# Adding the second residual on VectorE from a token-major copy instead of on TensorE

### What does this kernel compute?

```python
def layer(x):                          # x: (2, 8192, 1024)
    # random features; xis, proj_matrix and input_weights are inputs
    def rfs(v):
        dot  = v @ (xis[:, None] * proj_matrix).T
        corr = 0.5 * (v * v).sum(-1, keepdims=True) * xis**2
        return exp(xis) * exp(dot - corr) / 32
    x = layernorm(x + rfs(x) @ rfs(input_weights).T)
    # gated FFN, hidden 3072, int8-range weights times 1/127
    h = silu(x @ w_gate.T / 127) * (x @ w_up.T / 127)
    return layernorm(x + h @ (w_down.T / 127))
```

### What does the change do?

The normalized block of phase A is now also stored token-major to a new DRAM tensor `x1t`, 256 KB for each block. In phase B a block is loaded from there two blocks ahead into one of two buffers in place of `ABROW` and `SROW`, and VectorE's copy out of PSUM becomes a `scalar_tensor_tensor` that adds it. The eight identity matmuls of each block of phase B are gone; those of phase A stay. Writers of `X1TOK` wait for the store of the block they overwrite. Beside this, the small constants made from `xis` are computed before the first squares of the input and not after them, and two waits of ScalarE on them go.

```diff
@@ build_nc
+    x1t_h = nc.dram_tensor("x1t", [T, D], BF16)
...
+        def xres_ap(i):
+            return bf(ABROW_O + (i % 2) * 1024, 1024)
...
+        em.wait("vector", "XR", XR_ALL)
         em.inc("vector", "VE", lambda e: e.memset(ones_col, 1.0))
         em.inc("vector", "VE", lambda e: e.memset(epsc, 1e-5))
-        ev["ve_memsets"] = em.inc("vector", "VE", lambda e: e.memset(c512, 512.0))
+        em.inc("vector", "VE", lambda e: e.memset(c512, 512.0))
+        em.inc("vector", "VE", lambda e: e.tensor_scalar_add(biasW, xisc, -LN32))
+        em.inc("vector", "VE", lambda e: e.tensor_mul(ftmp, xisc, xisc))
+        ev["ve_consts"] = em.inc("vector", "VE", lambda e: e.scalar_tensor_tensor(
+            biasF, ftmp, -512.0, biasW, OP.mult, OP.add))
@@ emit_ln_head
-            ev[tag_f, i] = em.inc("vector", "VE", lambda e, ps=ps, dv=dv, negS=negS:
-                                  e.tensor_scalar(dv, ps, 1.0, 0.0, OP.mult, OP.add,
-                                                  accum_out=negS))
+            if phase == 1:
+                em.wait("vector", "XTL", ev["x1t_ld", i])
+                ev[tag_f, i] = em.inc(
+                    "vector", "VE",
+                    lambda e, ps=ps, dv=dv, negS=negS, xr=xres_ap(i):
+                    e.scalar_tensor_tensor(dv, ps, 1.0, xr, OP.mult, OP.add,
+                                           accum_out=negS))
+            else:
...
             if phase == 0 and i >= 4 * NT - 4:
...
+                em.wait("scalar", "XTS", ev["x1t_st", i - 4])
...
             if phase == 0 and i >= 4:
                 em.wait("vector", "MM", ev["mm_tr", i - 4])
+                em.wait("vector", "XTS", ev["x1t_st", i - 4])
@@ emit_ln_tail, emit_apply_v: after the normalized block of phase A is written
+        def emit_x1t_store(i, out_ap, eng):
+            em.wait("sync", eng, ev["se_apply", i])
+            em.wait("sync", "XTS", 16 * i)
+            ev["x1t_st", i] = em.inc(
+                "sync", "XTS",
+                lambda e, i=i, out_ap=out_ap: e.dma_start(
+                    x1t_h[i * 128:(i + 1) * 128, :], out_ap), 16)
@@ phase B
+        def emit_x1t_load(i):
+            em.wait("sync", "XTS", ev["x1t_st", i])
+            em.wait("sync", "XTL", 16 * i)
+            if i >= 2:
+                em.wait("sync", "VE", ev["psfreeB", i - 2])
+            ev["x1t_ld", i] = em.inc(
+                "sync", "XTL",
+                lambda e, i=i: e.dma_start(
+                    xres_ap(i), x1t_h[i * 128:(i + 1) * 128, :]), 16)
...
+                if pi == 0 and hc >= 20:
+                    em.wait("vector", "XTS",
+                            ev["x1t_st", 4 * (NT - 1) + hc - 20])
...
             if pi == 0:
+                emit_x1t_load(0)
+                emit_x1t_load(1)
...
-                for oc in range(DK):
-                    em.raw("tensor", lambda e, oc=oc, m=m, base=base, xb1=xb1: e.matmul(
-                        P1[:, base + oc * 128:base + oc * 128 + 128],
-                        bf(xb1 + oc * 512 + m * 128, 128), ident,
-                        start=False, stop=False))
...
                 emit_lnB(pi, (m,))
+                if i + 2 <= 4 * NT - 1:
+                    emit_x1t_load(i + 2)
```

More of the change, by code:

```diff
@@ L59 @@
 SEMS = ("GS", "XR", "MM", "VE", "SE", "ST", "XSS", "XSL",
-        "Lpj", "Lpj2", "Lab", "Liw", "Liw2", "Lxf0", "Lxf0b", "Lxf1", "Lwg", "Lwu", "Lwd")
+        "Lpj", "Lpj2", "Lab", "Liw", "Liw2", "Lxf0", "Lxf0b", "Lxf1", "Lwg", "Lwu", "Lwd",
+        "XTS", "XTL")
 class Sched:
@@ L222, in build_nc @@
         ftmp = fa(FTMP_O, DK)
+        em.wait("vector", "XR", XR_ALL)
         em.inc("vector", "VE", lambda e: e.memset(ones_col, 1.0))
         em.inc("vector", "VE", lambda e: e.memset(epsc, 1e-5))
-        ev["ve_memsets"] = em.inc("vector", "VE", lambda e: e.memset(c512, 512.0))
+        em.inc("vector", "VE", lambda e: e.memset(c512, 512.0))
[3 more added lines that the diff above has]
+            biasF, ftmp, -512.0, biasW, OP.mult, OP.add))
         def emit_ones_mm(t):
-            em.wait("tensor", "VE", ev["ve_memsets"])
+            em.wait("tensor", "VE", ev["ve_consts"])
             if t >= 1:
@@ L243, in emit_srow @@
         def emit_srow(t):
-            em.wait("scalar", "VE", ev["ve_memsets"])
             em.wait("scalar", "MM", ev["mm_ones", t])
@@ L278, in emit_mm1 @@
                         bfr(SROW_O + (t % 2) * 512, 512), start=False, stop=True))
-                em.wait("scalar", "VE", ev["ve_consts"])
                 em.wait("scalar", "MM", ev["mm_dot", k])
@@ L361, in emit_ln_head @@
             tag_f = "psfree" if phase == 0 else "psfreeB"
-            ev[tag_f, i] = em.inc("vector", "VE", lambda e, ps=ps, dv=dv, negS=negS:
-                                  e.tensor_scalar(dv, ps, 1.0, 0.0, OP.mult, OP.add,
-                                                  accum_out=negS))
+            if phase == 1:
[6 more added lines that the diff above has]
+            else:
+                ev[tag_f, i] = em.inc(
+                    "vector", "VE", lambda e, ps=ps, dv=dv, negS=negS:
+                    e.tensor_scalar(dv, ps, 1.0, 0.0, OP.mult, OP.add,
+                                    accum_out=negS))
             em.inc("vector", "VE", lambda e, negS=negS, negm=negm: e.tensor_scalar_mul(
@@ L420, in emit_ln_tail @@
                     out_ap, dv, AF.Identity, scale=rc_[:, 0:1], bias=nmrs))
+            if phase == 0:
+                emit_x1t_store(i, out_ap, "SE")
+        def emit_x1t_store(i, out_ap, eng):
[5 more added lines that the diff above has]
+                    x1t_h[i * 128:(i + 1) * 128, :], out_ap), 16)
         def emit_apply_v(i):
@@ L429, in emit_apply_v @@
                 e.tensor_scalar(out_ap, dv, rc_, nmrs, OP.mult, OP.add))
+            emit_x1t_store(i, out_ap, "VE")
         def emit_ln(i, ps, out_ap, phase):
@@ L515, in build_nc @@
         emit_xsq(0)
[L516 to L520, removed]
         emit_ones_mm(0)
```

### Where does the old version spend its time?

How to read it: one execution, slowest core, us unless ns; L and a number is a source line. 1 busy time by engine, 2 the same in 40 slices (tenths; PEclk the granted TensorE clock), 3 DMA queues, 4 the chain that set the end, 5 groups by cost and what they waited for, 6 DMA issues and landing times.

```text
span 730.0 us, 9060 instructions; the slowest of 8 cores (726.7 to 730.0 us)
## 1 busy us (share of the span) xinstructions
PE 699.0 (96%) x3424; PEld 313.7 (43%) x3424; DVE 179.4 (25%) x322; ACT 198.7 (27%) x328; POOL 9.1 (1%) x21
## 2 busy tenths in 40 slices
PE   2999999999989999999999999999999999999994
PEld 0333435444444444444444444444444444444442
DVE  1120344353242112113221121321112132112222
ACT  1222335353641111152311105231111432111122
POOL 2000000000000000000000000000000000000000
PEclk9999999999999999999999999999999999999997
DMA  8991030781075000010200001020000100000011
GB/s 120 164 350 57 2 57 1 172 348 57 2 309 210 1 0 1 1 59 29 87 1 0 1 1 57 30 87 0 1 1 1 58 30 29 1 1 1 1 58 58
DMA packets 5979, 44.63 MB, mean 61 GB/s; under 512 B 816, under 2 KB 816, under 8 KB 3248
## 3 DMA queue, kind: packets, MB, share of 16 engines
q0 software_dynamic: 2192, 27.27, 13.5%
q1 hardware_dynamic: 3744, 16.78, 6.2%
HBM read 30.42 MB, written 12.58 MB: 59 GB/s over the span
## 4 chain that ended last, share of the span: by engine, by line
PE 89%; DMA 5%; DVE 2%; ACT 1%; issue 1%; POOL 0%; DVEq 0%; ACTq 0%; SPq 0%; POOLq 0%
PE pt L662 23%; PE P L624 23%; PE P L719 22%; PE P L271 6%; PE P L450 5%; DMA bfarena<-iwT 5%; PE P L319 4%; PE P L276 1%; PE P L725 1%; PE P L735 1%; PE pt L483 1%; PE pt L235 1%; PE P L456 1%; PE P L462 1%; DVE bfarena L363 1%
## 5 line engine op out<-in xcount | busy, mean ns | idle before, releaser
L624 PE MATMUL P<-bfarena 128*128 128x512 bf16 x768 | 184.1, 381 | 0.0
L662 PE MATMUL pt<-bfarena 128*128 128x512 bf16 x768 | 181.8, 379 | 0.0
L719 PE MATMUL P<-bfarena 128*128 128x512 bf16 x736 | 163.2, 379 | 0.0
L675 DVE SCALAR_TENSOR_TENSOR bfarena<-pt,bfarena 128x512 bf16<-128x512 f32 x96 | 66.4, 692 | 245.4 <-PE pt L662 236.7
L643 ACT ACTIVATE bfarena<-P 128x512 bf16<-128x512 f32 x96 | 57.3, 597 | 239.1 <-PE P L624 230.6
L624 PEld LDWEIGHTS P<-bfarena 128*128 128x128 bf16 x768 | 75.1, 98 | 92.1 <-issue 1.2
L662 PEld LDWEIGHTS pt<-bfarena 128*128 128x128 bf16 x768 | 74.9, 97 | 92.5
L719 PEld LDWEIGHTS P<-bfarena 128*128 128x128 bf16 x736 | 71.9, 98 | 88.6
L363 DVE TENSOR_SCALAR_CACHE_REDUCE bfarena<-P 128x1024 bf16<-128x1024 f32 x32 | 39.2, 1225 | 202.5 <-PE P L735 144.7
L271 PE MATMUL P<-bfarena 128*128 128x512 bf16 x256 | 62.8, 388 | 3.6 <-DMA bfarena<-projT 3.6
L389 ACT ACTIVATE f32arena<-f32arena 128x1 f32<-128x1 f32 x32 | 9.4, 295 | 167.2 <-DVE f32arena L386 166.0
(11 more groups left out here) (58 smaller groups left out, 236.0 us busy)
## 6 DMA issues: line engine op xcount, KB each, us to landing
out<-f32arena SPq DMA_DIRECT2D x15, 512.0 KB, 2.6
bfarena<-wgT POOLq DMA_DIRECT2D x1, 6144.0 KB, 53.4
bfarena<-wdT POOLq DMA_DIRECT2D x3, 2048.0 KB, 13.3
bfarena<-wuT POOLq DMA_DIRECT2D x1, 4608.0 KB, 26.3
x1s<-bfarena SPq DMA_DIRECT2D x4, 1024.0 KB, 4.9
bfarena<-x1s SPq DMA_DIRECT2D x4, 1024.0 KB, 8.1
bfarena<-xfm POOLq DMA_DIRECT2D x3, 1024.0 KB, 14.1
bfarena<-projT POOLq DMA_DIRECT2D x2, 1024.0 KB, 19.0
```

The lines of the kernel that those rows point to most:

```text
L624: return e.matmul(pg, bf(WGT_O + dk * 3072 + hc * 128, 128), bf(xb1 + dk * 512, 512), start=(dk == 0), stop=(dk == DK - 1))
L662: return e.matmul(puj, bf(wu_off + hc * 128, 128), bf(xb1 + dk * 512, 512), start=(dk == 0), stop=(dk == DK - 1))
L675: "vector", "VE", lambda e, j=j, hc=hc, puj=puj: e.scalar_tensor_tensor(hact_ap(hc, 0, 512), puj, 1.0 / 16129.0, sg_ap(j), OP.mult, OP.mult))
L719: e.matmul(P1[:, base + oh * 512:base + oh * 512 + 512], hact_ap(hc, m * 128, 128), bf(reg + (hc % 8) * 1024 + oh * 512, 512), start=(hc = ...
```

### What were the times without the change?

| What | Value |
|---|---|
| Time, median of 2 runs (lowest, highest) | 731.06 us (730.18, 731.93) |
| Profiled execution: its own time / span of its slowest core | 731.54 us / 730.0 us |
| Spans of the 8 cores | 726.7 to 730.0 us |
| Granted TensorE clock, core of the page | 0.992 of full speed |
| TensorE matmul busy (PE) | 699.0 us, 96% |
| VectorE busy (DVE) | 179.4 us, 25% |
| ScalarE busy (ACT) | 198.7 us, 27% |
| DMA traffic | 44.63 MB, mean 61 GB/s |
| Chain that ended last | PE 89%, DMA 5%, DVE 2%, ACT 1%, issue 1% |

### What did the forecast say?

The prediction took TensorE to set the end in phase B, its down-product matmuls running without a gap. Sixteen identity groups of 0.44 us gave 731.06 - 7.0 = 724.1 us, range 721.5 to 727.5.

### What happened to the run time?

Faster: a run takes 1.0% less time than it did.

| | before | after |
|---|---|---|
| Time, median (lowest to highest) | 730.8 us (730.18 to 732.01) | 723.5 us (722.54 to 724.29) |
| Ratio after / before, 95% interval | | 0.9898 [0.9885, 0.9911] |
| Profiled execution: time / span of its slowest core | 731.54 / 730.0 us | 722.54 / 721.0 us |
| Spans of the 8 cores | 726.7 to 730.0 us | 718.9 to 721.0 us |
| PE busy, matmuls | 699.0 us, 3424 | 691.4 us, 3296 |

The change makes the kernel 7.3 us faster, and the interval puts the gain between 6.5 and 8.4 us (0.0089 and 0.0115 of 730.8).

A forecast was written before the change was run, and what follows sets the result against it.

The forecast's parts named there:

- the base of the sum: Time of the kernel before, taken as 731.06 us, from which the forecast subtracted 7.0 us.
- The price of a group: Phase B, TensorE's down product: each identity group takes 0.44 us of the path; sixteen taken out save 7.0 us.
- VectorE's add: Copy out of PSUM, phase B: scalar_tensor_tensor takes 1226 ns against the copy's 1225 ns, so VectorE gets no longer work.
- The new transfers: 16 stores and 16 loads of 256 KB each, loads issued about two blocks ahead: none of their waits ends last.
- The way to the other side: Phase A: stores queued on SyncE hold up squares; 12 blocks paying 4.9 us add 59 us, 783 us; slower-by-over-2% chance 0.03.
- The constants: Start of the kernel: moving them should change nothing, since the start waits for input transfers.
- the tail behind the last block: End of the kernel: expected to stay as it is, since VectorE's operation takes 1226 ns against the copy's 1225 ns.

### Why was the prediction right?

The main cause of the gain is the sixteen groups of eight identity matmuls that left TensorE's path in phase B. With these matmuls alone taken out and nothing put in their place the kernel gained 0.84% (0.67 to 1.02), about as much as the whole change, 1.02% (0.89 to 1.15); with them put back beside the new path it took 729.73 us against 730.64 us before. The forecast was 724.1 us and 723.5 us was measured; 0.3 of the 0.6 us between them is the base of the sum, 731.06 us, where more executions gave 730.8 us.

- The price of a group. It was taken as 0.44 us, from the start of the eight matmuls to the start of what follows, and not as the 0.61 us that their row lists, which overlaps the next row. Sixteen times 0.44 is 7.0 us, and from the first down matmul to the last pair the time fell from 425.3 to 418.3 us on one core, 7.0 us, and by 6.9 to 7.0 us on the others. With 0.61 us the forecast would have been a gain of 9.8 us, more than the interval allows (6.5 to 8.4). The Trainium skill, "TensorE: Matmul & The Clock Gate", section "Wait — 56ns, not 53.3ns?", gives 55.6 ns from start to start for matmuls of 128 columns back to back at full clock; 0.44 us for eight, 55 ns each, agrees, at a granted clock of 0.992 to 0.997.
- VectorE's add. The step was that a two-input operation on 128x1024 elements takes as long as the copy. It does: 1225 ns for both, and the row used for it read SBUF, where the new operation reads PSUM and SBUF. The Trainium skill, "VectorE: DVE Perf Modes", section "The TRN2 errata — SBUF-src ops pay a fixed extra latency per instruction", gives (N+151)/0.96 ns for a two-input float32 add, from which 1224 ns for 1024 elements is an estimate; the trace agrees with it here, for another two-input operation with a PSUM and a bfloat16 input.
- The new transfers. They were expected to end no wait that counts. With all of them in place and the matmuls put back, the kernel was not slower than before (ratio 0.9987, interval 0.9977 to 0.9998), and no wait of TensorE names them. On one core each load was issued 13 us or more ahead of its copy and landed within 6.4 us. The trace puts two of VectorE's waits down to loads, but the loads those two copies need had landed long before. One copy in 16 starts 0.35 us late, and the kernel before has such a copy too, without any of these loads. With the matmuls taken out and nothing put in their place, the stretch from the first down matmul to the last pair takes 418.2 us on all cores, against 418.3 to 418.4 us with the full change, so the new path costs at most 0.2 us there.
- The way to the other side, a whole store paid by each of 12 blocks of phase A, did not happen: phase B's down product started at the same time (291.4 and 291.3 us on one core; 290.9 to 294.3 us over the cores of both kernels), and 14 of the 16 stores landed in 2.0 to 2.7 us. Its price, 4.9 us from a store four times as large, was still no ceiling: two stores took 9.4 and 12.0 us, while the queue of the input and weight loads held 67% and 97% of the DMA engines. For the second no later block of phase A waits, and TensorE's waits did not grow (19.8 us before and 19.9 us after on one core). The prediction had not weighed such stores, so that they cost nothing is partly luck.
- The constants. Moving them was expected to change nothing, and the kernel before with this move alone gave a ratio of 1.0001 (0.9991 to 1.0011).
- The one step that was off: "I expect the tail behind the last block to stay as it is". The tail, from the start of the last pair of down matmuls to the end, became 0.7 us shorter, 10.3 to 9.6 us on one core. About 0.4 us lies in how soon SyncE issues the first half of the last store after ScalarE is done (0.51 us before, 0.13 us after) and about 0.4 us in how soon the second half lands (2.99 and 2.60 us after its issue). VectorE's and ScalarE's part of the tail did stay, to within 0.1 us (6.39 and 6.42 us on one core). Forty idle waits added to SyncE's program of the kernel before had the same 0.4 us effect on the issue, so a longer program of SyncE is enough to bring it; that this is how the change did it is inferred. The 7.0 and the 0.7 us make 7.7 us in the profiled spans of that core; the timed gain of 7.3 us holds it within its interval of 6.5 to 8.4 us. The times alone don't tell 7.0 from 7.7 us.

### What carries over to other kernels?

In this kernel's down product TensorE ran without a gap, and a residual added by identity matmuls cost its columns in full, 0.44 us for each 128x1024 block. VectorE made a pass out of PSUM anyway and had idle time there, and the add rode on that pass in the same 1225 ns, at the price of a token-major copy that must be at hand in time (8.4 MB more DMA traffic, 53.00 against 44.63 MB). Look for these two conditions elsewhere. Price a group of pipelined matmuls from its start to the start of the next group, not by its listed busy time. And when two versions differ by less than a microsecond at the end of the program, compare the last issue of each queue before looking for a cause in the work: here 40 instructions that do nothing moved it by 0.4 us. Where a view names a transfer as the releaser of a wait, check when the transfer that is needed was issued and landed: here it was named and had landed 12 us before.

### What did the runs show of the hardware that was not expected?

A packet of an instruction queue in the last 4.5 us goes with a late issue of the last store. With it (the kernel before, the one with the constants moved, the one with only the matmuls taken out) SyncE took 0.51 to 0.54 us from ScalarE's end to the first half of the last store; without it (the full change, the matmuls put back, the forty idle waits) 0.11 to 0.14 us, on all eight cores of each. The forty waits, which add only instructions to SyncE, made the kernel before faster by 0.17% (0.06 to 0.29). Why the second half of the last store lands 0.4 us sooner on most cores, and on two cores of that run did not, stays open.

The landing time of one and the same kind of store varied sixfold within the kernel after: on one core 14 stores of 256 KB landed in 2.0 to 2.7 us, and the two under way while another queue took 67% and 97% of the 16 DMA engines in 9.4 and 12.0 us. The releaser that the profile names for a wait can be the wrong transfer: a copy of VectorE at 339.25 us was put down to a load, and the load that it needs had been issued at 323.98 us and had landed 3.3 us later.
